# An image kernel in one launch: the order of work at its stage change and in its last two bands, rearranged

## The diff under test

Image 0's second half of the weights (sets 3 to 5, which only minimal bands use) is made by VectorE behind `pairs` of the last map step instead of ahead of the first band's split, and TensorE waits for it before the first minimal product instead of before the first direct one. ScalarE reads the first direct band's first bank pair and seeds it for the second direct band ahead of `put(NE - 1)` instead of behind it. VectorE's wait for `banks_set` and TensorE's wait for `v_pads_set` at the head of `main` go or move. On TensorE the last direct band's six rows, which all stood among the products of the last minimal band but one, are spread over the last two minimal bands; VectorE's read of its second bank pair and its store move behind accordingly.

```diff
@@ -1270,6 +1270,8 @@
                 if step:
                     put(step - 1)
             positive(NE - 1)
+            act.wait_ge(map_done, NE - 1)
+            ahead.second_seed(act)
             put(NE - 1)
             act.wait_ge(map_done, NE)
 
@@ -1334,7 +1336,7 @@
                     dve.wait_ge(stat_used, NCK)
                     ahead.spread(dve)
                     ahead.pads(dve)
-                    ahead.build(dve)
+                    ahead.build_part(dve, 0, 0)
                     ahead.split(dve, 0)
                 while step and now < 16 * step - 3:
                     stat(now)
@@ -1345,6 +1347,7 @@
                 while step and now < 16 * step:
                     stat(now)
                     now += 1
+            ahead.build_part(dve, 0, 1)
             ahead.split(dve, 1)
             outer(NE - 1)
 
@@ -1635,6 +1638,17 @@
             act.activation(g_bank[g], e_rows[:, :, b, g, :, :].rearrange("p r q w -> p r (q w)"), ACT.Identity,
                            scale=lane(r_out, i), bias=lane(mean_r, i)).then_inc(g_seeded, 1)
 
+        def read_first(act, j):
+            i, b = direct(j)
+            if j:
+                act.wait_ge(stored[0], 64 * j)
+            act.wait_ge(g_done, 2 * j + 1)
+            act.activation(stage[0][:, :, 0, :], g_bank[0], ACT.Identity, scale=lane(m_out, i)).then_inc(g_read[0], 1)
+
+        def second_seed(act):
+            read_first(act, 0)
+            seed_direct(act, 1, 0)
+
         def first_seed(act):
             act.wait_ge(banks_set, 1)
             for g in range(2):
@@ -1771,10 +1785,6 @@
                 step(pool.tensor_tensor(lo, w32, hi, ALU.subtract))
             pool.sem_inc(built, 1)
 
-        def build(dve):
-            for h in range(2):
-                build_part(dve, 0, h)
-
         def clear(pe, data, banks):
 
             for k in banks:
@@ -1803,7 +1813,7 @@
                 if j:
                     pe.wait_ge(built, direct(j)[0])
                 else:
-                    pe.wait_ge(building, 11)
+                    pe.wait_ge(building, 6)
             row(pe, j, 0, 0)
             row(pe, j, 0, 1)
 
@@ -1820,6 +1830,9 @@
             return product(pe, minimal(j)[0], s, (v_hi, v_lo), rows_of, 4, False)
 
         def product_m2(pe, j):
+            if j == 0:
+                pe.wait_ge(building, 11)
+                pe.wait_ge(v_pads_set, 4)
             pe.wait_ge(sums_split, j + 1)
             pe.wait_ge(a_seeded, j + 1)
             sums_product(pe, j, 4, lambda k: slice(12 + 2 * k, 14 + 2 * k)).then_inc(m2_done, 1)
@@ -1874,9 +1887,12 @@
             load(sp, 3)
             load(sp, 4)
             for q in range(NW):
-                store_direct(q)
+                if q < NW - 1:
+                    store_direct(q)
                 if q:
                     store_minimal(q - 1)
+                if q == NW - 1:
+                    store_direct(q)
                 load(sp, 2 * q + 5)
                 load(sp, 2 * q + 6)
             store_minimal(NW - 1)
@@ -1914,13 +1930,6 @@
                     act.wait_ge(stored[1], 64 * j)
                 act.activation(stage[1][:, :, :, 0:W], a_bank.rearrange("p r (g w) -> p r g w", g=2), ACT.Identity,
                                scale=lane(m_out, i)).then_inc(even_read, 1)
-
-            def read_first(j):
-                i, b = direct(j)
-                if j:
-                    act.wait_ge(stored[0], 64 * j)
-                act.wait_ge(g_done, 2 * j + 1)
-                act.activation(stage[0][:, :, 0, :], g_bank[0], ACT.Identity, scale=lane(m_out, i)).then_inc(g_read[0], 1)
 
             def seed_minimal(j):
                 i, b = minimal(j)
@@ -1939,9 +1948,9 @@
                     double(q)
                 if q >= 0 and q + 2 < ND:
                     full(act, q + 2)
-                if q + 1 < ND:
-                    read_first(q + 1)
-                if q + 2 < ND:
+                if 0 < q + 1 < ND:
+                    read_first(act, q + 1)
+                if 1 < q + 2 < ND:
                     seed_direct(act, q + 2, 0)
                 if q + 1 < NW:
                     sums_high(q + 1)
@@ -2009,7 +2018,6 @@
                     dve.scalar_tensor_tensor(stage[1][:, r, :, W:NT], b_bank[:, r, :].rearrange("p (g w) -> p g w", g=2), lane(m_out, i),
                                              e_rows[:, r, b, :, 1, :], ALU.mult, ALU.add).then_inc(odd_read, 1)
 
-            dve.wait_ge(banks_set, 2)
             for q in range(-1, NW):
                 if q > 0:
                     odd_rows(q - 1)
@@ -2024,24 +2032,37 @@
                 if q + 1 < NW:
                     differences(q + 1)
                     sums_low(q + 1)
-                if q + 1 < ND:
+                if q == NW - 1:
+                    read_second(q)
+                elif q + 1 < ND - 1:
                     read_second(q + 1)
             odd_rows(NW - 1)
 
         def tensor(pe):
-            pe.wait_ge(v_pads_set, 4)
-            for q in range(NW):
+            last = ND - 1
+            for q in range(NW - 2):
                 j = q + 1
-                if j < ND:
-                    first_direct(pe, j)
+                first_direct(pe, j)
                 product_m2(pe, q)
-                if j < ND:
-                    middle_direct(pe, j)
+                middle_direct(pe, j)
                 product_m1(pe, q)
-                if j < ND:
-                    last_direct(pe, j)
+                last_direct(pe, j)
                 product_m0(pe, q)
                 product_m3(pe, q)
+            first_direct(pe, last)
+            product_m2(pe, NW - 2)
+            row(pe, last, 0, 2).then_inc(g_done, 1)
+            product_m1(pe, NW - 2)
+            pe.wait_ge(g_seeded, 2 * last + 2)
+            row(pe, last, 1, 0)
+            product_m0(pe, NW - 2)
+            product_m3(pe, NW - 2)
+            product_m2(pe, NW - 1)
+            row(pe, last, 1, 1)
+            product_m1(pe, NW - 1)
+            row(pe, last, 1, 2).then_inc(g_done, 1)
+            product_m0(pe, NW - 1)
+            product_m3(pe, NW - 1)
 
         def gpsimd(pool):
             for buf in (v_hi, v_lo):
```

More of the change, by code:

```diff
@@ L81 @@
 Link = namedtuple("Link", "cleared einv_ready b32_in act_rows dve_rows first_split emx emax_part emax_all spread_max sx stat_in unit")
-Ahead = namedtuple("Ahead", "load weights_load dummies pads norms spread build normed high full split edges root partners sets spread_rows clear first_seed conv_first conv_rest")
+Ahead = namedtuple("Ahead", "load weights_load dummies pads norms spread build_part normed high full split edges root partners sets spread_rows clear first_seed second_seed conv_first conv_rest")
 def input_transform():
@@ L2067, in gpsimd @@
                 pool.wait_ge(filled, fill_of(i, BOTTOM))
-        ahead = Ahead(load=load, weights_load=weights_load, dummies=dummies, pads=pads, norms=norms, spread=spread, build=build,
+        ahead = Ahead(load=load, weights_load=weights_load, dummies=dummies, pads=pads, norms=norms, spread=spread, build_part=build_part,
                       normed=lambda act: act.wait_ge(normed, 1), high=high, full=full, split=split, edges=edges, root=root_of, partners=partners,
-                      sets=sets, spread_rows=spread_rows, clear=clear, first_seed=first_seed, conv_first=conv_first, conv_rest=conv_rest)
+                      sets=sets, spread_rows=spread_rows, clear=clear, first_seed=first_seed, second_seed=second_seed, conv_first=conv_first, conv_rest=conv_rest)
         return Programs(sync, tensor, scalar, vector, gpsimd), ahead
```

## The computation

```python
x0 = x
x = _gn(x)                                   # 32 groups, over (2, H, W)
res = conv3x3(x, W_id, b_id)
cA, cH, cV, cD = _swt2_level3(x[0])
low_att = _attention(cA[None], DCT_LOW, ...)
high_att = _attention(stack of cH, cV, cD, DCT_HIGH, ...)
dmt = jnp.concatenate([low_att, high_att], axis=1)      # 4 * 64 channels, image 0 only
out = jax.nn.leaky_relu(conv3x3(dmt, W_enc, b_enc), 0.01)
return x0 + out + res
```

## Where the time went without the edit

| what | us |
|---|---|
| median of 3 runs | 1794.45 (1792.29 to 1796.72) |
| the profiled execution's own time | 1792.46 |
| its span in the profile | 1790.7 |
| TensorE busy in the span | 1753.9 (98%) |
| VectorE busy | 1377.6 (77%) |
| ScalarE busy | 1288.0 (72%) |
| GpSimd busy | 665.7 (37%) |

### One profiled run, no edit

One profiled execution on the slowest core, in us unless ns is written; L12 is line 12 of the kernel. 1 busy time (PEld: TensorE's weight loads), 2 busy tenths in 40 slices (PEclk: granted clock), 3 DMA queues, 4 the chain that ended last, 5 costly groups with the idle time before them and its releaser, 6 DMA issues.

```text
span 1790.7 us, 69361 instructions
## 1 busy us (share of the span) xinstructions
PE 1753.9 (98%) x31540; PEld 1506.5 (84%) x31540; DVE 1377.6 (77%) x1807; ACT 1288.0 (72%) x1395; POOL 665.7 (37%) x449
## 2 busy tenths in 40 slices
PE   9999999999999999989999999999999999999997
PEld 9997999999999999975879888667877868996676
DVE  5665577777877877768788788888788887887875
ACT  5554666666666666667878787787878878787884
POOL 0005788888888888744003003011030030030000
PEclk9999999999999999999999999999999999999999
DMA  9884399888888888547999999999999999999994
GB/s 188 244 291 142 108 256 247 207 208 217 211 216 217 214 214 216 140 110 179 249 228 239 235 252 236 234 249 230 242 231 255 239 227 241 241 245 225 251 238 138
DMA packets 132966, 391.86 MB, mean 219 GB/s; under 512 B 49884, under 2 KB 50656, under 8 KB 118464
## 3 DMA queue, kind: packets, MB, share of 16 engines
q1 hardware_dynamic: 132672, 387.43, 83.7%
HBM read 258.88 MB, written 128.45 MB: 216 GB/s over the span
## 4 chain that ended last, share of the span: by engine, by line
PE 52%; ACT 1%; issue 1%; DVE 1%; POOL 0%; DVEq 0%
PE ps L1791 52%; ACT pool_of L1614 0%; DVE pool_of L1621 0%; DVE ps L2001 0%; POOL big L1396 0%; DVE tail L1980 0%; ACT big L1166 0%; ACT pool_of L1908 0%; ACT big L1892 0%; ACT big L1900 0%; ACT big L1179 0%; ACT pool_of L1608 0%; ACT ps L1635 0%; ACT ps L1929 0%; DVE tail L1994 0%
## 5 line engine op out<-in xcount | busy, mean ns | idle before, releaser
L1791 PE MATMUL ps<-big,tail 64*64 64x448 f16 x3840 | 331.1, 349 | 4.1 <-DVE ps L2001 1.2
L1791 PE MATMUL ps<-pool_of 64*64 64x448 f16 x5184 | 310.6, 352 | 10.5 <-DVE pool_of L1627 4.2
L1791 PE MATMUL ps<-big,pool_of 64*64 64x448 f16 x3552 | 306.2, 350 | 4.5 <-issue 3.7
L1791 PE MATMUL ps<-pool_of,tail 64*64 64x448 f16 x4896 | 304.0, 349 | 2.6 <-issue 2.6
L1292 DVE BATCH_NORM_STATS2 pool_of<-big 128x6 f32<-128x448 f32 x392 | 232.3, 616 | 78.5 <-DMA big<-in_x 78.4
L1791 PEld LDWEIGHTS ps<-pool_of 64*64 64x64 f16 x5184 | 219.9, 107 | 61.6 <-issue 10.7
L1791 PEld LDWEIGHTS ps<-pool_of,tail 64*64 64x64 f16 x4896 | 202.7, 106 | 53.6 <-issue 3.3
L1066 PE MATMUL ps<-pool_of 112*128 112x246 f16 x1344 | 218.8, 271 | 3.4 <-DVE pool_of L1280 1.4
L1070 PE MATMUL ps<-pool_of 112*128 112x168 f16 x1344 | 217.8, 243 | 0.0
L1791 PEld LDWEIGHTS ps<-big,tail 64*64 64x64 f16 x3840 | 182.4, 106 | 41.7 <-issue 3.9
L1791 PEld LDWEIGHTS ps<-big,pool_of 64*64 64x64 f16 x3552 | 174.5, 106 | 43.6 <-issue 6.6
(11 more groups left out here) (254 smaller groups left out, 3940.0 us busy)
## 6 DMA issues: line engine op xcount, KB each, us to landing
out<-tail SPq DMA_DIRECT2D x448, 224.0 KB, 3.6
big<-in_x SPq DMA_DIRECT2D x392, 224.0 KB, 5.2
pool_of<-in_x SPq DMA_DIRECT2D x139, 560.0 KB, 7.5
tail<-in_x SPq DMA_DIRECT2D x69, 560.0 KB, 7.7
pool_of<-row_filtered SPq DMA_DIRECT2D x110, 224.0 KB, 4.0
row_filtered<-big SPq DMA_DIRECT2D x2, 6272.0 KB, 22.8
pool_of<-in_x SPq DMA_DIRECT2D x30, 392.0 KB, 7.9
row_filtered<-big SPq DMA_DIRECT2D x4, 1568.0 KB, 9.1
```

The costliest lines, as they stand in the source:

```text
L1791: mm = pe.matmul(psum[bank + r][C * k:C * k + C, 0:NT], wt[i % 2][lanes, h, s, kx, :], v[u][lanes, rows_of(k), kx:kx + W], start=False, st ...
```

## Measured

About level: a run takes 0.29% less time than it did.

The changed kernel takes 1789.26 us (median of 17 runs, 1783.52 to 1795.91), the kernel before 1793.99 us beside it (17 runs, 1791.02 to 1801.45). The ratio is 0.9971, with a 95% interval of 0.9961 to 0.9981: 5.2 us faster, between 3.4 and 7.0 us.

What follows compares the result with a forecast made beforehand. TensorE, busy for 98% of the span, was taken as the limit, with gains only where it waits. Stage change 4.5 plus end 2.3 less last stores 0.5 gave 6.3 us faster, so 1788.1 us, between 1785.0 and 1791.8.

Steps and rivals of the forecast that it cites:

- First band 3 us earlier: Stage change: without the weights' second half, VectorE's first split ends near 794.3 us, so TensorE and `pairs` start about 3 us earlier.
- The map's chain 2.5 us earlier: Stage change: the weights' half falls between `pairs` and the second split, so the last map step's chain moves up only about 2.5 us.
- ScalarE's bank read and seed ahead of `put`, 2.1 us: Stage change: the bank read and seed fit into ScalarE's 2.20 us wait ahead of the last `put`, another 2.1 us.
- The chain's 4.5 us: Stage change: sums' high part, low part, second seed and doubled bank gate the first minimal band; 4.5 us gained, kept by TensorE.
- The end, 2.3 us: Kernel's end: a row of 36 matmuls covers TensorE's waits for the doubling and the odd seed, some 2.3 us with hand-overs.
- The last stores queue, 0.5 us back: Kernel's end: the last direct store now comes just ahead of the last minimal one, which costs 0.5 us.
- The way to slower: Weights' half beside GpSimd delays second split and last map step some 2 us, last stores queue; 1797 us, chance of slower 0.04.

## Afterwards

### Why the prediction came near, and which of its terms were off

The main cause of the measured 5.2 us is that two stretches in which TensorE waited became shorter. The stage change became 2.6 us shorter, as the first direct band no longer waits for weights that it does not use and ScalarE's bank read and seed fall into a wait. The last minimal band became 2.8 us shorter, as rows of the last direct band fill two waits in it. With the stage change alone the kernel was 3.1 us faster (ratio 0.9983), with the end alone 2.5 us (0.9986), with both 5.2 us (0.9971, 0.9961 to 0.9981). The forecast was 6.3 us faster, 1788.1 us; measured were 1789.26 us. The sum was 1 us too large because one term was, by 1.9 us, and two errors of the other sign, 0.5 us each, hid half of it; that part of the agreement is luck.

- **First band 3 us earlier, since its split no longer waits for the second half of the weights: held.** From the map's last run of 107 matmuls to the first band it was 11.34 us before and 8.53 us after, 2.8 us. The split did suffer from GpSimd beside it, as forecast (4.08 us instead of 2.50).
- **The map's chain 2.5 us earlier: this step failed, 1.3 us came.** The chain runs over GpSimd's leaky sum and ScalarE's last write of the map, `put`, to ScalarE's first operation for a minimal band, the sums' high part. Up to the start of the leaky sum the 2.5 us were there (from 19.91 to 17.42 us, counted from the start of those 107 matmuls like all times below). Then the leaky sum took 2.95 us instead of 2.09, and the last `put` 3.00 us instead of 2.64, so that `put` ended at 23.41 instead of 24.67. VectorE, rid of its wait for the cleared banks and early by itself, had started an operation with two SBUF inputs 0.08 us ahead of the leaky sum. With VectorE held until the leaky sum had ended, that sum took 2.10 us and the sums' high part came 0.72 us earlier. But VectorE's own differences then ran late and nothing was gained (the first minimal band's even rows were read at 42.86 instead of 42.78 us). The `put` stayed at 2.93 us in that run, so what makes it longer is open. The prediction counted GpSimd's hold on VectorE, and not VectorE's on GpSimd.
- **ScalarE's bank read and seed ahead of `put`, 2.1 us: held on ScalarE, but alone it was worth less.** They lie inside the wait for the leaky sum, as forecast, and the sums' high part follows `put` at once. But with both halves of the weights ahead of the first split again, and the read and seed early, the even rows were read 0.99 us earlier than before (44.41 against 45.40 us), as the slower leaky sum takes 0.87 us back. With the weights' second half late, but the read and seed behind `put` again, it was 1.78 us. The two add up to 2.8 us, and 2.6 us came with both.
- **The chain's 4.5 us is the gain, and TensorE keeps it: failed twice.** The chain itself gained 3.35 us (the sums' high part started at 23.43 instead of 26.78). And of these TensorE kept 2.62 us: it had worked ahead and then waited 3.22 us in one piece for the first minimal band, and its clock was granted at 0.52 in the 6.04 us behind, the 1.2 GHz level. It reached the even rows' product later than ScalarE's chain allowed. With the wait filled by twelve matmuls whose output nothing reads the clock was 1.00 and that product started 0.6 us earlier. The kernel before had two such stretches (0.84 over 8.34 us, 0.64 over 4.72 us), but TensorE then waited for the chain anyway (0.28 and 0.43 us), so they cost it nothing at that point. With the end alone changed, the second of them was at 1.00 and the even rows were read no earlier (45.47 us against 45.40). The prediction left the clock out. The Trainium skill, "TensorE: Matmul & The Clock Gate", section "What's actually happening", says that the throttled level is the default and that activity releases it; the rows agree, with 0.52 behind the wait and 1.00 where the wait was filled.
- **The end, 2.3 us: held, and 0.5 us more.** In the kernel before, TensorE's two waits in the last minimal band came to 1.09 and 1.18 us with hand-overs; in the kernel after both are gone. A product that stands between waits takes 1.93 us for its 36 matmuls, six in a row 10.49 us, 1.75 us each; that is the rest of 2.8 us.
- **The last stores queue, 0.5 us back: did not happen.** From the last matmul to the end were 6.80 us before and 6.82 us after, so the direct store just ahead did not delay the last one.

In sum: 4.5 + 2.3 - 0.5 was forecast, 2.6 + 2.8 - 0.0 found in the traces. The way to slower that the prediction named, the weights' half delaying the second split past its old place, had no part in it: VectorE's operations of the last map step that follow that split ran 2.5 us earlier, not later.

### What to carry to other kernels

When work of one engine moves earlier, look at what it will stand beside: an operation of VectorE with two SBUF inputs that starts just ahead of one of GpSimd puts most of its own time onto GpSimd's chain (0.85 us for an operation of 1.08 us here), and holding it back only moved the delay to VectorE's. A chain that becomes shorter pays only as far as the next engine can follow; here a TensorE that was early waited 3.22 us in one piece and came back at a granted clock of 0.52 for 6.04 us. At a kernel's end, independent products put between dependent ones win back the waits and also the time that a product standing alone takes longer.

### What the runs showed of the hardware

**The shared access of VectorE and GpSimd goes by who starts first.** GpSimd's leaky sum (two SBUF inputs, 896 elements in each partition) took 2.09 to 2.10 us where it had started first or alone, and 2.95 to 2.96 us in the five kernels in which VectorE was early, beside a two-input operation of VectorE of 1.08 us that had started 0.08 to 0.09 us earlier. The other way round, VectorE's first split took 4.08 us instead of 2.50 where a GpSimd operation of 2.60 us had started 0.88 us ahead of it, and the VectorE differences behind the leaky sum's start took 3.80 us instead of 2.01 (in a later band). The Trainium skill, "SBUF — State Buffer", section "SBUF: two separate sides", calls the shared pair "an exclusive lock, not a bandwidth split"; these durations agree.

**TensorE stops without a releaser.** The waits of TensorE between 826 and 1760 us that have no releaser, first of the kernel before, then of the kernel after (engine, line, releaser: total us, times, longest us):

```profile
PE ps L1791 <- issue: 10.8, 13, 1.8
```
```profile
PE ps L1801 <- issue: 12.1, 12, 1.7
```

With the stage change alone they came to 8.3 us. In all eight kernels there were such stops, of 0.2 to 2.1 us, most of them near places some 85 to 105 us apart, and with other lengths in each trace. With them one trace's span tells little: the stretch between the two changed places was 1.0 us longer after than before, with the 72 matmuls that left it counted, and the start of the map's last run of matmuls lay between 784.41 and 789.73 us. What causes them stays open.
